# Attention and a gated feed-forward on eight cores: three score buffers instead of two, one bank for each other use, and a new order of TensorE's work

## The chip, the cores and the metric

The kernel runs on all 8 cores of one Trainium2 chip; each takes one of the 8 sequences (512 tokens of 128 features), and the cores exchange nothing. The time is that of the slowest core, in microseconds of device time; lower is better. Names of the engines: PE is TensorE, ACT is ScalarE, DVE is VectorE, POOL is GpSimd, SP issues most of the DMAs.

## What is computed

Cut from the reference, per sequence:

```
xn = layernorm(x)                                   # no weights
zn = layernorm(xn) * ln_w + ln_b
q, k, v = split(zn @ W_qkv + b_qkv)                 # 16 heads of 8
attn = softmax(q @ k.T / sqrt(8))                   # 512 x 512 per head
a = xn + concat(attn @ v) @ W_proj + b_proj
xr, xk = mu * xn + (1 - mu) * (xn shifted by one token)
f = sigmoid(xr @ W_r.T) * (relu(xk @ W_k.T)**2 @ W_v.T)
out = x + a + f
```

## The kernel before

16 heads form 4 groups (NG) of 4 heads (GH). Keys come in 4 tiles of 128 (NT). A unit u is one group and one key tile (u = 4 g + kt, 16 units); a tile is one head of a unit, scores of 128 keys x 512 queries, which fill one PSUM bank. So there are 64 tiles. PSUM has 8 banks, used as `bank[:, i, :]`.

**The loop.** A step is two tiles (PAIR), so 32 steps (STEPS) in two buffers of two banks (banks 0 to 3). PE writes the two scores of a step (`scores`, L432: K is 32 rows, one group of rows for each head), ACT takes the exponential of both banks at once into `probs` (L379), and PE multiplies the four heads of a whole unit with v (`times_v`, L450), added up over the 4 key tiles of a group in one bank. In this text that is PV(u). v carries ones, so the same product gives the denominators. There is no maximum; the exponent is shifted by a constant, and a branch to an exact form (not taken here) covers denominators out of range. When a group is done, DVE turns the bank into `o_T` (`heads`, L656), takes the reciprocal and fills `msa`. The first unit is done in four parts, by halves of the queries (`scores_by_halves`, L415, Exps at L369), the last unit's four tiles are exponentiated by halves of the queries (L389), and its PVs too (LAST_PV).

**The order of PE** is written out: after step s (from 3, every second) comes the PV of the unit (s - LAG) / 2, and after the steps in the table AFTER_STEP half a job: `qk` (q and k of groups 2 and 3, L456), `xn_t` (transposes of xn, L477, not split), `ffn_r`, `ffn_v` (L460) and `ffn_k` (L489). Every engine works through its queue in order; a semaphore wait at an instruction holds back all behind it. A step s waits for the Exp of step s - 2, which frees its banks.

**The other banks.** J = 4 and 5: the jobs, alternately, the first k product, v's product, and the last step's scores (which therefore wait for `s_ffn`). O = 6 and 7: the sums of the groups alternately, the first q products and the later half of the first k product.

**DVE** makes q and k in fp16 pairs (`k_high`, `k_low`, `stack`), v (L706), xn, then the rows of the second pair out of the qk product (`second_rows`, L636), both `second_stacks` (groups 2 and 3), xn_T, mix_t, mixed (L734), then heads(0), k_relu, heads(1), ffn, heads(2) and the end. **ACT** computes the gate (a tanh of ffn_r's product, L383) after the Exp of step 19 (GATE_STEP).

Of the kernel before, what the change touches and what calls it, by code (L numbers as in the profile page):

```python
# [13 lines left out]
P = 128  # L14
# [11 lines left out]
UNITS = NG * NT  # L26
PAIR = 2
PAIRS = GH // PAIR
STEPS = UNITS * PAIRS
LAG = 3  # L30
SLOTS = 4
# [13 lines left out]
FIRST = 2 * PAIRS  # L45
# [9 lines left out]
    1: ("qk", 0), 2: ("qk", 1), 10: ("xn_t", 0), 14: ("ffn_r", 0), 16: ("ffn_k", 0), 18: ("ffn_k", 1), 19: ("ffn_r", 1),  # L55
    22: ("ffn_v", 0), 24: ("ffn_v", 1),
}
GATE_STEP = 19
FIRST_KEYS = (0, 1, 2)


def build(nc, z, w_all, cols, rows, out):
    with ExitStack() as ctx:
# [43 lines left out]
        probs = sb("probs", [P, SLOTS, GH, T])  # L107
# [31 lines left out]
        S, J, O = 0, 4, 6  # L139
        Q0 = (O, O + 1)  # L140
        K0 = (J, O)
        ZN_BANK = (J, J + 1)
        V_BANK = J + 1
        JOB_BANK = {"qk": J, "xn_t": J + 1, "ffn_r": J, "ffn_k": J + 1, "ffn_v": J}
        LAST_PV = (O + 1, O)

        Y_PARTS = ((S, range(HTILES)),) + tuple((S + 1 + n, range(t, t + 1)) for n, t in enumerate(range(HTILES, NT)))
        COUNT_BANK = J

# [192 lines left out]
        def _(act):  # L342
# [22 lines left out]
            for n in range(FIRST):  # L365
                i, pair = divmod(n, PAIRS)
                first = step_banks(pair)[0]
                act.wait_ge(s_scores, n + 1)
                nc.scalar.activation(probs[:, 0, PAIR * pair:PAIR * (pair + 1), half(i)],  # L369
                                     bank[:, first:first + PAIR, half(i)], ACT.Exp, scale=EXP_SCALE, bias=-SHIFT)\  # L370
                    .then_inc(s_probs, 1)
            for s in range(PAIRS, STEPS - PAIRS):
                u, pair = divmod(s, PAIRS)
                heads = slice(PAIR * pair, PAIR * (pair + 1))
                first = step_banks(s)[0]
                if u >= SLOTS:
                    act.wait_ge(s_pv, pv_done(u - SLOTS))
                act.wait_ge(s_scores, step_done(s))
                nc.scalar.activation(probs[:, u % SLOTS, heads, :], bank[:, first:first + PAIR, :], ACT.Exp,  # L379
                                     scale=EXP_SCALE, bias=-SHIFT).then_inc(s_probs, 1)  # L380
                if s == GATE_STEP:
                    act.wait_ge(s_r_ps, 1)
                    nc.scalar.activation(gate[:, :], bank[:, JOB_BANK["ffn_r"], :], ACT.Tanh, scale=0.5)\  # L383
                        .then_inc(s_gate, 1)
            u = UNITS - 1
            act.wait_ge(s_pv, pv_done(u - SLOTS))
            act.wait_ge(s_scores, step_done(STEPS - 1))
            for i in range(2):
                nc.scalar.activation(  # L389
                    probs[:, u % SLOTS, :, half(i)], bank[:, J - PAIR:J + PAIR, half(i)], ACT.Exp, scale=EXP_SCALE,  # L390
                    bias=-SHIFT).then_inc(s_probs, 1)

            again = again_if_needed(act)
            with act.If_ne(again, 0):
                for e in range(H):
                    act.wait_ge(s_x_max, 2 * e + 2)
                    for qt in range(NT):
                        nc.scalar.activation(probs[:, 0, qt, :], bank[:, S + qt, :], ACT.Exp, scale=SCALE,
                                             bias=x_bias[:, qt:qt + 1], accum_out=x_den[:, qt:qt + 1])\
                            .then_inc(s_x_probs, 1)  # L400
# [3 lines left out]
        def _(pe):  # L404
            def scores_by_halves(i, pair):

                if pair == 0:
                    pe.wait_ge(s_q_st, i + 1)
                    pe.wait_ge(s_k_st, 1)
                if i:  # L410
                    pe.wait_ge(s_probs, pair + 1)
                for n, at in enumerate(step_banks(pair)):
                    j = PAIR * pair + n
                    own = slice(CW * j, CW * (j + 1))
                    mm = nc.tensor.matmul(bank[:, at, half(i)], k_st[own, 0, tile(0)], q_st[own, 0, half(i)], start=True,  # L415
                                          stop=True)
                mm.then_inc(s_scores, 1)

            def scores(s):
                u, pair = divmod(s, PAIRS)  # L420
                g, kt = divmod(u, NT)
                if pair == 0 and (g > 0 and kt == 0 or u in FIRST_KEYS):
                    pe.wait_ge(s_q_st, g + 2)
                    pe.wait_ge(s_k_st, FIRST_KEYS.index(u) + 1 if g == 0 else len(FIRST_KEYS) + g)
                if s == STEPS - 1:
                    pe.wait_ge(s_ffn, 1)
                else:
                    pe.wait_ge(s_probs, step_done(s - PAIRS))
                for i, at in enumerate(step_banks(s)):
                    j = PAIR * pair + i  # L430
                    own = slice(CW * j, CW * (j + 1))
                    mm = nc.tensor.matmul(bank[:, at, :], k_st[own, g, tile(kt)], q_st[own, g, :], start=True, stop=True)  # L432
                mm.then_inc(s_scores, 1)

            def times_v(u):
                g, kt = divmod(u, NT)
                if u == 0:
                    pe.wait_ge(s_v, 1)
                    pe.wait_ge(s_k_pair, 3)
                if kt == 0 and g >= 2:  # L440
                    pe.wait_ge(s_o, 3 if g == NG - 1 else g - 1)
                if g < NG - 1:
# [20 lines left out]
            def job(name, part):  # L463
                at = JOB_BANK[name]
                tiles = range(part * HTILES, (part + 1) * HTILES)
                if name == "qk":
                    if part == 0:
                        pe.wait_ge(s_w_second, 2)
                        pe.wait_ge(s_k_pair, 2)
                    mm = project(w_second[:, :], part, at, half(part))  # L470
                    if part == 1:
                        mm.then_inc(s_qk_ps, 1)
                elif name == "xn_t":
                    pe.wait_ge(s_xn, NT)
                    pe.wait_ge(s_v, 1)
                    for t in range(NT):
                        mm = nc.tensor.transpose(bank[:, at, tile(t)], xn[:, t, :], ident[:, :])  # L477
                    mm.then_inc(s_xn_ps, 1)
                elif name == "ffn_r":
                    if part == 0:  # L480
                        pe.wait_ge(s_mix, 4)
                        pe.wait_ge(s_qk_rows, 2 * PAIR_G)
                    mm = by_tokens(at, mixed[:, 0, :], w_rT, tiles, part * HTILES)
                    if part == 1:
                        mm.then_inc(s_r_ps, 1)
                elif name == "ffn_k":
                    if part == 0:
                        pe.wait_ge(s_xn_T, 2)
                    mm = nc.tensor.matmul(bank[:, at, half(part)], w_kT, mixed[:, 1, half(part)], start=True, stop=True)  # L489
                    if part == 1:  # L490
                        mm.then_inc(s_k_ffn, 1)
                elif name == "ffn_v":
                    if part == 0:
                        pe.wait_ge(s_act, 1)
                        pe.wait_ge(s_gate, 1)
                    mm = by_tokens(at, k_act, w_vT, tiles, part * HTILES)
                    if part == 1:
                        mm.then_inc(s_v_ffn, 1)

            def warm_up(times):  # L500
                zeros = nc.const_aps.tensor(0.0, [P, P])
                for i in range(times):
                    nc.tensor.matmul(bank[:, S + PAIR + i % PAIR, 0:P], zeros, zeros, start=True, stop=True)  # L503
# [31 lines left out]
            for pair in range(PAIRS):  # L535
                scores_by_halves(0, pair)

            first_k(1)
            for pair in range(PAIRS):
                scores_by_halves(1, pair)  # L540
            job(*AFTER_STEP[PAIRS - 1])

            for s in range(PAIRS, STEPS):
                scores(s)
                if s >= LAG and (s - LAG) % PAIRS == 0:
                    times_v((s - LAG) // PAIRS)
# [303 lines left out]
```

## Time and profile before

| | us |
|---|---|
| median of 3 runs (52.75 to 52.84) | 52.82 |
| the profiled execution | 52.76 |
| its span on the slowest core, core 2 (the cores: 50.0 to 51.0) | 51.0 |
| PE matmul busy, 312 instructions | 42.9 (84%) |
| ACT busy, 42 instructions | 35.4 (70%) |
| DVE busy, 91 instructions | 28.3 (56%) |

The span is the part from the first to the last instruction; some 1.8 us of the time lie around it. Busy time of PE is not PE at its peak, since matmuls overlap. In rows of a timeline, the first column is the start in us from the span's start, the second the length, then engine, line, operation, output <- inputs with shapes, the count, and in brackets the idle time ahead of it with what ended it.

### The profile page before, as it was taken

Reading aid. Unit: us, or ns where it says so; the run is one execution under the profiler, and the core shown is the slowest. Engines: PE = TensorE matmul, PEld = TensorE weight load, DVE = VectorE, ACT = ScalarE, POOL = GpSimd, SP = SyncE. Lnnn points to the kernel's source line nnn. Section 1 sums busy time; section 2 is a strip of 40 time slices with the busy share of each in tenths; the row PEclk is TensorE's granted clock in tenths of the full one; section 3 lists DMA queues with packets and bytes.
Section 4 is the critical chain, followed back from the end, with each engine's and each line's share of the span. In section 5 each row is a group of like instructions: output and inputs, shape, how many; then the busy total and the mean of one; then the engine's idle time right before and its main releaser. Section 6 shows DMA issues by size and latency. Waiting matters only on the chain.

```text
span 51.0 us, 872 instructions; the slowest of 8 cores (50.0 to 51.0 us)
## 1 busy us (share of the span) xinstructions
PE 42.9 (84%) x312; PEld 19.8 (39%) x312; DVE 28.3 (56%) x91; ACT 35.4 (70%) x42; POOL 9.6 (19%) x21
## 2 busy tenths in 40 slices
PE   2999977977999598999589999979999788972810
PEld 2999957934311111412061331505161322412500
DVE  0049800799999998998990007700039700059850
ACT  0900336749797999997967979599997999950000
POOL 3965991000009910000000001600000000000000
PEclk9999999999999999999999999999999999999999
DMA  0482680000000000000000000000000000000032
GB/s 0 118 143 59 135 210 7 0 0 0 0 0 19 0 0 0 0 0 0 0 0 0 0 0 0 0 0 0 0 13 6 0 0 0 0 0 0 0 128 78
DMA packets 1156, 1.17 MB, mean 23 GB/s; under 512 B 256, under 2 KB 1024, under 8 KB 1152
## 3 DMA queue, kind: packets, MB, share of 16 engines
q1 hardware_dynamic: 1008, 1.11, 9.0%
q8 instruction: 2, 0.03, 0.2%
q10 hardware_dynamic: 144, 0.01, 0.2%
q14 instruction: 2, 0.02, 0.1%
HBM read 0.86 MB, written 0.26 MB: 22 GB/s over the span
## 4 chain that ended last, share of the span: by engine, by line
PE 43%; DVE 38%; ACT 9%; issue 6%; DVEq 0%; ACTq 0%
PE bank L450 13%; PE bank L503 12%; ACT probs L379 7%; PE bank L432 6%; PE bank L460 6%; DVE rows_qk L636 5%; DVE mixed L734 3%; DVE q_st L649 3%; PE bank L489 2%; DVE k_st L652 2%; PE bank L456 2%; DVE q_hi L646 2%; DVE k_hi L619 2%; DVE k_st L630 2%; DVE xn L605 2%
## 5 line engine op out<-in xcount | busy, mean ns | idle before, releaser
L379 ACT ACTIVATE probs<-bank 128x1024 f32<-128x1024 f32 x28 | 27.0, 1026 | 2.3 <-PE bank L432 2.1
L450 PE MATMUL bank<-probs,v_sb 128*32 128x512 f32 (+1 forms) x160 | 17.2, 517 | 0.8 <-DVE o_T L656 0.3
L432 PE MATMUL bank<-q_st,k_st 32*128 32x512 f16 x60 | 10.4, 384 | 1.1 <-ACT probs L379 0.8
L432 PEld LDWEIGHTS bank<-q_st,k_st 32*128 32x128 f16 x60 | 2.6, 90 | 14.5 <-ACT probs L379 9.0
L503 PE MATMUL bank<-const-float32-0.0 128*128 128x128 f32 x26 | 5.9, 427 | 1.0 <-PEq L843 1.0
L503 PEld LDWEIGHTS bank<-const-float32-0.0 128*128 128x128 f32 x26 | 5.6, 331 | 0.9 <-issue 0.9
L450 PEld LDWEIGHTS bank<-probs,v_sb 128*32 128x32 f32 x160 | 3.5, 108 | 5.8 <-issue 2.7
L338 POOL TENSOR_TENSOR k_act<-k_relu 128x512 f32<-128x512 f32 x1 | 1.0, 1041 | 13.6 <-DVE k_relu L738 13.6
L743 DVE SCALAR_TENSOR_TENSOR ffn<-gate,bank 128x512 f32<-128x512 f32 x1 | 0.7, 689 | 5.0 <-PE bank L460 5.0
L753 DVE STREAM_TRANSPOSE o_T<-bank 128x256 f32<-128x256 f32 x2 | 0.9, 450 | 4.6 <-PE bank L450 4.6
L738 DVE TENSOR_SCALAR k_relu<-bank 128x512 f32<-128x512 f32 x1 | 0.7, 692 | 4.1 <-PE bank L489 4.1
L369 ACT ACTIVATE probs<-bank 128x512 f32<-128x512 f32 x4 | 2.1, 594 | 0.9 <-PE bank L415 0.9
L673 DVE BATCH_NORM_STATS2 bn<-z_sb 128x6 f32<-128x128 f32 x4 | 1.0, 285 | 3.2 <-DMA z_sb<-z 3.2
L456 PE MATMUL bank<-zn_T,w_first 128*128 128x256 f32 x8 | 2.2, 401 | 0.6 <-ACT zn_T L350 0.6
L619 DVE TENSOR_SCALAR k_hi<-bank,col_sb 128x128 f16<-128x128 f32 (+1 forms) x3 | 1.2, 389 | 2.8 <-PE bank L456 2.8
L333 POOL TENSOR_TENSOR y_part<-z_sb,xn 128x512 f32<-128x512 f32 x1 | 1.3, 1281 | 7.5 <-DVE xn L605 7.5
L636 DVE STREAM_SHUFFLE rows_qk<-bank 128x512 int32<-128x512 int32 x4 | 2.7, 739 | 0.0
L346 ACT ACTIVATE w_first<-w_sb 128x128 f32<-128x128 f32 x2 | 0.5, 300 | 3.1 <-DMA w_sb<-w_all 3.1
L460 PE MATMUL bank<-w_sb,msa_T 128*128 128x128 f32 x8 | 1.4, 300 | 1.0 <-DVE msa_T L758 0.9
L656 DVE STREAM_TRANSPOSE o_T<-bank 128x512 f32<-128x512 f32 x3 | 2.1, 707 | 0.0
L346 ACT ACT_TABLE_LOAD x1 | 1.3, 1283 | 1.1 <-PEq L843 1.1
L460 PE MATMUL bank<-w_sb,mixed 128*128 128x128 f32 x8 | 1.4, 300 | 0.7 <-DVE mixed L734 0.7
(70 smaller groups left out, 50.5 us busy)
## 6 DMA issues: line engine op xcount, KB each, us to landing
w_sb<-w_all SPq DMA_DIRECT2D x1, 320.0 KB, 3.5
z_sb<-z SPq DMA_DIRECT2D x2, 128.0 KB, 2.7
out<-y_sb SPq DMA_DIRECT2D x2, 128.0 KB, 1.7
w_sb<-w_all SPq DMA_DIRECT2D x1, 128.0 KB, 3.9
row_sb<-rows SPq DMA_DIRECT2D x1, 128.0 KB, 4.0
col_sb<-cols ACTq DMA_DIRECT2D x1, 5.5 KB, 2.6
```

The lines of the kernel that those rows point to most:

```text
L346: nc.scalar.activation(*first_weights(x), ACT.Copy, scale=GROW).then_inc(s_w_first, 1)
L369: nc.scalar.activation(probs[:, 0, PAIR * pair:PAIR * (pair + 1), half(i)], bank[:, first:first + PAIR, half(i)], ACT.Exp, scale=EXP_SCALE ...
L379: nc.scalar.activation(probs[:, u % SLOTS, heads, :], bank[:, first:first + PAIR, :], ACT.Exp, scale=EXP_SCALE, bias=-SHIFT).then_inc(s_pr ...
L432: mm = nc.tensor.matmul(bank[:, at, :], k_st[own, g, tile(kt)], q_st[own, g, :], start=True, stop=True)
L450: mm = nc.tensor.matmul(bank[CW * j:CW * (j + 1), at, 0:tokens.stop - tokens.start], v_sb[:, kt, GH * g + j, :], probs[:, u % SLOTS, j, to ...
L456: return nc.tensor.matmul(bank[:, at, to], w, zn_T[:, half(i)], start=True, stop=True)
L460: mm = nc.tensor.matmul(bank[:, at, tile(to0 + n)], of[:, tile(t)], w, start=True, stop=True)
L503: nc.tensor.matmul(bank[:, S + PAIR + i % PAIR, 0:P], zeros, zeros, start=True, stop=True)
L619: nc.vector.tensor_scalar(k_hi[:, a:b], k_keys(a, b), low, None, ALU.mult).then_inc(s_k_hi, 1)
L636: nc.vector.stream_shuffle(rows_qk[:, g2, x, :].bitcast(I32), bank[:, JOB_BANK["qk"], :].bitcast(I32), rows_from).then_inc(s_qk_rows, 1)
L649: nc.vector.scalar_tensor_tensor(q_st[:, g, :], q_rows, bias, q_hi[:, :], ALU.add, ALU.subtract)\
L656: nc.vector.transpose(o_T[:, g % 2, :, :].rearrange("p b c -> p (b c)"), bank[:, O + g % 2, :])\
```

## The change

- **Score buffers.** Six banks (0 to 5) in three buffers of two, in the order 0, 4, 2 (BUFFER_OF), so step m waits for the Exp of step m - 3. The first unit is three parts (FIRST_PARTS): all four heads of the first half of the queries, then two heads and two heads of the second half. The other 60 tiles are 30 steps, counted from 1. The last two steps are exchanged, so that their four tiles lie in banks 2 to 5.
- **One bank O (6)** for all PVs and for v's product, **one bank J (7)** for all jobs, the first k products (the second waits until the first is read), and the first half of the last group's PV. The first PV of each next group waits until DVE has turned the last group out of O.
- **Slots of probabilities**: 20 single tiles instead of 4 units (16 tiles).
- **The order**: AFTER_STEP now holds the PVs too, and jobs are whole. ffn_k comes ahead of ffn_r and is one matmul of 512 columns. On DVE, v stands ahead of the second half of k, heads(0) ahead of xn_T, and the second `second_stacks` behind mixed.

```
 AFTER_STEP = {
-    1: ("qk", 0), 2: ("qk", 1), 10: ("xn_t", 0), 14: ("ffn_r", 0), 16: ("ffn_k", 0), 18: ("ffn_k", 1), 19: ("ffn_r", 1),
-    22: ("ffn_v", 0), 24: ("ffn_v", 1),
+    2: (0,), 3: ("qk",), 5: (1,), 7: (2,), 9: (3,), 10: ("xn_t",), 12: (4,), 13: (5,), 15: (6,), 16: ("ffn_k",), 17: (7,),
+    19: (8,), 20: ("ffn_r",), 21: (9,), 22: ("ffn_v",), 23: (10,), 25: (11,), 27: (12,), 29: (13,), 30: (14, 15),
 }
 GATE_STEP = 19
+FIRST_PARTS = ((0, range(0, GH), 0), (GH, range(0, 2), 1), (2, range(2, GH), 1))
+BUFFER_OF = (0, 4, 2)
...
+            def scores(m):
+                pe.wait_ge(s_probs, FIRST + m - BUFFERS)
...
+                if g < NG - 1:
+                    halves = ((O, slice(0, T)),)
...
+                    if kt == 0 and at == O and g > 0:
+                        pe.wait_ge(s_o, g)
+                    if kt == 0 and at == J:
+                        pe.wait_ge(s_ffn, 1)
...
+            first_scores(0)
+            first_scores(1)
+            pe.wait_ge(s_k_pair, 2)
             first_k(1)
-            for pair in range(PAIRS):
-                scores_by_halves(1, pair)
-            job(*AFTER_STEP[PAIRS - 1])
+            first_scores(2)
...
-            for g2 in range(PAIR_G):
-                second_stacks(g2)
+            second_stacks(0)
+            heads(0)
...
-            heads(0)
+            second_stacks(1)
```

PE, from the first scores to the first PVs. Before (L415 and L432 are scores, L456 the products first_k and qk, L450 a PV):

```order
L415 MATMUL bank<-q_st,k_st 128x256 x3
L456 MATMUL bank<-zn_T,w_first 128x256 [waits zn_T_halves_done]
L415 MATMUL bank<-q_st,k_st 128x256 [waits probs_ready,k_stacks_done,q_stacks_done]
L415 MATMUL bank<-q_st,k_st 128x256
L415 MATMUL bank<-q_st,k_st 128x256 [waits probs_ready]
L415 MATMUL bank<-q_st,k_st 128x256
L456 MATMUL bank<-zn_T,w_second 128x256 [waits k_pairs_done,weights_of_second_pair_done]
L432 MATMUL bank<-q_st,k_st 128x512 [waits probs_ready,k_stacks_done,q_stacks_done]
L432 MATMUL bank<-q_st,k_st 128x512
L456 MATMUL bank<-zn_T,w_second 128x256
L432 MATMUL bank<-q_st,k_st 128x512 [waits probs_ready]
```

The same place of the changed kernel, where L414 and L427 are scores, L452 first_k and qk, L446 a PV:

```order
L414 MATMUL bank<-q_st,k_st 128x256 [waits q_stacks_done]
L414 MATMUL bank<-q_st,k_st 128x256
L452 MATMUL bank<-zn_T,w_first 128x256 [waits zn_T_halves_done,k_pairs_done]
L414 MATMUL bank<-q_st,k_st 128x256 [waits probs_ready,q_stacks_done]
L414 MATMUL bank<-q_st,k_st 128x256
L427 MATMUL bank<-q_st,k_st 128x512 [waits k_stacks_done,q_stacks_done,probs_ready]
...
L446 MATMUL bank<-probs,v_sb 32x512 [waits probs_ready,v_done]
L446 MATMUL bank<-probs,v_sb 32x512 x3
L427 MATMUL bank<-q_st,k_st 128x512 [waits k_stacks_done,q_stacks_done,probs_ready]
L427 MATMUL bank<-q_st,k_st 128x512
L452 MATMUL bank<-zn_T,w_second 128x256 [waits k_pairs_done,weights_of_second_pair_done]
L452 MATMUL bank<-zn_T,w_second 128x256
```

first_k(1) moved behind two more scores and gained a wait, and both halves of qk moved behind PV(0) and step 3.

PE around ffn_k, in the changed kernel (L475 is ffn_k; before, its halves stood after steps 16 and 18):

```order
L475 MATMUL bank<-mixed,w_sb 128x512 [waits mix_steps_done,xn_T_done]
L427 MATMUL bank<-q_st,k_st 128x512 [waits probs_ready]
L427 MATMUL bank<-q_st,k_st 128x512
L446 MATMUL bank<-probs,v_sb 32x512 [waits probs_ready]
L446 MATMUL bank<-probs,v_sb 32x512 x3
L427 MATMUL bank<-q_st,k_st 128x512 [waits probs_ready]
L427 MATMUL bank<-q_st,k_st 128x512
L427 MATMUL bank<-q_st,k_st 128x512 [waits probs_ready]
L427 MATMUL bank<-q_st,k_st 128x512
L446 MATMUL bank<-probs,v_sb 32x512 [waits probs_ready,heads_turned]
```

The PV with the wait for `heads_turned` is PV(8); two steps stand side by side ahead of it, and ffn_r, which stood here in halves, comes after step 20.

DVE, from the second `second_stacks` of before to the turn of heads(0) (L656):

```order
L652 TENSOR_TENSOR k_st<-rows_qk,k_hi 128x512 [waits k_high_parts_done]
L723 COPY xn_T<-bank 128x512 [waits xn_turned]
L724 COPY xn_T<-bank 128x127
L730 TENSOR_SCALAR mix_t<-xn_T,one_minus_mu 128x512 [waits xn_T_done,bias_of_q_and_mu_steps_done,constants_set]
L730 TENSOR_SCALAR mix_t<-xn_T,one_minus_mu 128x512
L734 SCALAR_TENSOR_TENSOR mixed<-xn_T,col_sb,mix_t 128x512 [waits mix_steps_done] x2
L656 STREAM_TRANSPOSE o_T<-bank 128x512 [waits pv_products_done]
```

In the changed kernel, from the first of the two (L637 is the turn of heads(0), L627 starts the second `second_stacks`):

```order
L633 TENSOR_TENSOR k_st<-rows_qk,k_hi 128x512 [waits k_high_parts_done]
L637 STREAM_TRANSPOSE o_T<-bank 128x512 [waits pv_products_done]
L645 RECIPROCAL r_den<-o_T 128x16 [waits heads_turned]
L647 TENSOR_TENSOR msa<-o_T,r_den 128x16x8 [waits r_den_done]
L703 COPY xn_T<-bank 128x512 [waits xn_turned]
L704 COPY xn_T<-bank 128x127
L710 TENSOR_SCALAR mix_t<-xn_T,one_minus_mu 128x512 [waits xn_T_done,bias_of_q_and_mu_steps_done,constants_set]
L710 TENSOR_SCALAR mix_t<-xn_T,one_minus_mu 128x512
L714 SCALAR_TENSOR_TENSOR mixed<-xn_T,col_sb,mix_t 128x512 [waits mix_steps_done] x2
L627 TENSOR_SCALAR q_hi<-rows_qk,b_q,col_sb 128x512 [waits k_stacks_done,q_stacks_done,rows_of_second_pair_done]
```

heads(0) moved ahead of xn_T, and four instructions of the second stacks moved behind mixed.

## Rows read from the trace of the kernel before

**Rows 1.** Window: length, busy (count) of PE, PEld, DVE, ACT, POOL, PEclk, DMA.

```profile
11.00:46.00 35.00, 32.12 (x254) 10.15 (x254) 20.58 (x56) 31.45 (x35) 3.59 (x3) 1.00 0.00 1
```

**Rows 2.** The waits: who waited for whom, us in total, times, longest.

```profile
PEld bank L432 <- ACT probs L379: 9.0, 14, 1.2
...
ACT probs L379 <- PE bank L432: 2.1, 7, 0.4
```

**Rows 3.** Timeline of ACT: start us, us, engine line op, count, idle before.

```profile
10.95 2.15 ACT L369 ACTIVATE probs<-bank 128x512 f32<-128x512 f32 x4 [0.87 <-PE bank L415]
13.36 1.97 ACT L379 ACTIVATE probs<-bank 128x1024 f32<-128x1024 f32 x2 [0.27 <-PE bank L432]
15.62 7.57 ACT L379 ACTIVATE probs<-bank 128x1024 f32<-128x1024 f32 x8 [0.29 <-PE bank L432]
...
26.75 1.02 ACT L379 ACTIVATE probs<-bank 128x1024 f32<-128x1024 f32 x1 [0.42 <-PE bank L432]
...
32.86 0.60 ACT L383 ACTIVATE gate<-bank 128x512 f32<-128x512 f32 x1 [0.55 <-PE bank L460]
...
39.47 3.90 ACT L379 ACTIVATE probs<-bank 128x1024 f32<-128x1024 f32 x4 [0.29 <-PE bank L432]
43.31 1.94 ACT L389 ACTIVATE probs<-bank 128x1024 f32<-128x1024 f32 x2
```

**Rows 4.** Timeline of PE, from the first scores to PV(0).

```profile
10.63 0.29 PE L415 MATMUL bank<-q_st,k_st 32*128 32x256 f16 x4 [0.26 <-DVE k_st L630]
10.85 0.70 PE L456 MATMUL bank<-zn_T,w_first 128*128 128x256 f32 x2
...
12.30 0.70 PE L456 MATMUL bank<-zn_T,w_second 128*128 128x256 f32 x2
12.93 0.39 PE L432 MATMUL bank<-q_st,k_st 32*128 32x512 f16 x2
...
14.20 1.06 PE L450 MATMUL bank<-probs,v_sb 128*32 128x512 f32 x8
15.20 0.58 PE L432 MATMUL bank<-q_st,k_st 32*128 32x512 f16 x4
```

**Rows 5.** Timeline of PE, around the jobs and at the last half of PV(15).

```profile
25.62 0.71 PE L460 MATMUL bank<-w_sb,mixed 128*128 128x128 f32 x4 [0.66 <-DVE mixed L734]
26.26 0.39 PE L432 MATMUL bank<-q_st,k_st 32*128 32x512 f16 x2
26.58 1.06 PE L450 MATMUL bank<-probs,v_sb 128*32 128x512 f32 x8
...
32.11 0.71 PE L460 MATMUL bank<-w_sb,mixed 128*128 128x128 f32 x4
32.75 0.39 PE L432 MATMUL bank<-q_st,k_st 32*128 32x512 f16 x4
...
45.30 0.64 PE L450 MATMUL bank<-probs,v_sb 128*32 128x256 f32 x8 [0.28 <-ACT probs L389]
```

**Rows 6.** Timeline of DVE, at the first instruction of each piece named.

```profile
11.24 0.28 DVE L623 TENSOR_TENSOR k_pair<-bank,k_hi 128x128 f16<-128x128 f32 x1
...
15.18 0.74 DVE L636 STREAM_SHUFFLE rows_qk<-bank 128x512 int32<-128x512 int32 x1
...
17.88 0.55 DVE L646 TENSOR_SCALAR q_hi<-rows_qk,b_q,col_sb 128x512 f16<-128x512 f32 x1
...
22.34 0.68 DVE L723 COPY xn_T<-bank 128x512 f32<-128x512 f32 x1
...
24.16 1.41 DVE L734 SCALAR_TENSOR_TENSOR mixed<-xn_T,col_sb,mix_t 128x512 f32<-128x512 f32 x2
25.48 0.71 DVE L656 STREAM_TRANSPOSE o_T<-bank 128x512 f32<-128x512 f32 x1
...
26.51 0.29 DVE L666 TENSOR_TENSOR msa<-o_T,r_den 128x128 f32<-128x128 f32 x1
...
46.01 0.45 DVE L753 STREAM_TRANSPOSE o_T<-bank 128x256 f32<-128x256 f32 x1
```

More of the change, by code:

```diff
@@ L44 @@
 WARM_UP = 13
-FIRST = 2 * PAIRS
 C_BQ, C_LNW, C_LNB, C_MU, C_LOW = 0, NG + 1, NG + 2, NG + 3, NG + 5
@@ L138, in build @@
         bank = ctx.enter_context(nc.psum_tensor("bank", [P, 8, T], F32))
[L139 to L147, printed above, removed]
+        O, J = BUFFERS * PAIR, BUFFERS * PAIR + 1
+        Q0 = (GH, GH + 1)
+        ZN_BANK = (J, O)
+        V_BANK = O
+        LAST_PV = (J, O)
+        Y_PARTS = ((PAIR, range(HTILES)),) + tuple((PAIR + 1 + n, range(t, t + 1)) for n, t in enumerate(range(HTILES, NT)))
         COUNT_BANK = J
+        XS, XJ, XO = 0, 4, 6
         s_z = [sem(f"z_half{i}_loaded") for i in range(2)]
@@ L363, in _ @@
                 q_high(i)
-            for n in range(FIRST):
-                i, pair = divmod(n, PAIRS)
-                first = step_banks(pair)[0]
+            for n, (first, heads, i) in enumerate(FIRST_PARTS):
+                at = slot(heads[0])
                 act.wait_ge(s_scores, n + 1)
-                nc.scalar.activation(probs[:, 0, PAIR * pair:PAIR * (pair + 1), half(i)],
-                                     bank[:, first:first + PAIR, half(i)], ACT.Exp, scale=EXP_SCALE, bias=-SHIFT)\
-                    .then_inc(s_probs, 1)
@@ L372, in _ @@
[L372 to L379, printed above, removed]
+                nc.scalar.activation(probs[:, at:at + len(heads), half(i)], bank[:, first:first + len(heads), half(i)],
+                                     ACT.Exp, scale=EXP_SCALE, bias=-SHIFT).then_inc(s_probs, 1)
@@ L382, in _ @@
                     act.wait_ge(s_r_ps, 1)
[L383 to L387, printed above, removed]
+                    nc.scalar.activation(gate[:, :], bank[:, J, :], ACT.Tanh, scale=0.5).then_inc(s_gate, 1)
+            first, at = step_bank(STEPS), slot(TILES - GH)
@@ L414, in scores_by_halves @@
                     own = slice(CW * j, CW * (j + 1))
-                    mm = nc.tensor.matmul(bank[:, at, half(i)], k_st[own, 0, tile(0)], q_st[own, 0, half(i)], start=True,
-                                          stop=True)
+                    mm = nc.tensor.matmul(bank[:, first + j - heads[0], half(i)], k_st[own, 0, tile(0)],
+                                          q_st[own, 0, half(i)], start=True, stop=True)
                 mm.then_inc(s_scores, 1)
[L419 to L430, printed above, removed]
+            def scores(m):
+                pe.wait_ge(s_probs, FIRST + m - BUFFERS)
+                for i, t in enumerate(step_tiles(m)):
+                    u, j = divmod(t, GH)
+                    g, kt = divmod(u, NT)
+                    if j == 0 and (g > 0 and kt == 0 or u in FIRST_KEYS):
+                        pe.wait_ge(s_q_st, g + 2)
+                        pe.wait_ge(s_k_st, FIRST_KEYS.index(u) + 1 if g == 0 else len(FIRST_KEYS) + g)
@@ L431, in scores @@
                     own = slice(CW * j, CW * (j + 1))
-                    mm = nc.tensor.matmul(bank[:, at, :], k_st[own, g, tile(kt)], q_st[own, g, :], start=True, stop=True)
+                    mm = nc.tensor.matmul(bank[:, step_bank(m) + i, :], k_st[own, g, tile(kt)], q_st[own, g, :],
+                                          start=True, stop=True)
                 mm.then_inc(s_scores, 1)
@@ L461, in by_tokens, with job @@
                 return mm
-            def job(name, part):
-                at = JOB_BANK[name]
-                tiles = range(part * HTILES, (part + 1) * HTILES)
+            def job(name):
                 if name == "qk":
[L467 to L472, printed above, removed]
+                    pe.wait_ge(s_w_second, 2)
+                    pe.wait_ge(s_k_pair, len(FIRST_KEYS))
+                    for i in range(2):
+                        mm = project(w_second[:, :], i, J, half(i))
+                    mm.then_inc(s_qk_ps, 1)
@@ L479, in job @@
                 elif name == "ffn_r":
[L480 to L491, printed above, removed]
-                elif name == "ffn_v":
[L493 to L498, printed above, removed]
+                    pe.wait_ge(s_relu, 1)
```

145 lines of the change are left out of this document (79 added, 66 removed).

## The prediction

> **What bounds the kernel now.** Read in this order. The windows from 11 to 46 us, where all sixteen heads are scored, exponentiated and multiplied, show PE busy for 32.12 us and ACT for 31.45 us of 35 at a granted clock of 1.00 [rows 1]. The two engines carry nearly the same load, so neither is far ahead of the other, and each stands a little: the waits name 9.0 us of weight loads held until an Exp is done, and only 2.1 us of Exps held for scores [rows 2]. The ACT timeline shows where. Exps run back to back (eight in 7.57 us, each 1.03 long, so a new one every 0.935 us; four in 3.90 give 0.958; I take 0.945), and between such trains stand short waits such as the 0.42 us at 26.75 and the one of 0.55 before the gate [rows 3]. From the first Exp of two whole banks at 13.36 to the last two at 43.31 are 29.95 us, while 28 Exps of 0.945 and a gate of 0.5 make 26.95: the waits, each with the 0.08 us by which back-to-back Exps overlap, cost 3.0 us [rows 3].
>
> The PE timelines give prices. A score step (two matmuls) costs 0.32 us before the next form may start (26.26 to 26.58), a product of probabilities with v, here PV(u) for unit u, 1.00 us (14.20 to 15.20), half a job 0.64 us (32.11 to 32.75) [rows 4, 5]. From PE's start on a step to the Exp's start pass 0.49 us (26.26 to 26.75) [rows 3, 5]. From an Exp's end to PE's start 0.05 us (45.25 to 45.30), so 1.08 us from its start [rows 3, 5].
>
> **The start.** The first unit's first half becomes one Exp over four banks, in place of two. Its four matmuls took 0.29 us from 10.63 [rows 4]; so it starts at 11.02 instead of the first of two at 10.95. Then come two Exps at 0.52 and 0.59 us (four made 2.15) [rows 3]. The later key product first_k(1) moves from 10.85 behind the end of the key subtraction, 11.24 + 0.28 = 11.52 [rows 4, 6], since J is one bank now; it holds PE from 11.57 to 12.20 and then releases the third part of the scores. It delays the third Exp to 12.48, which costs nothing, as the second ends its turn then: 11.02 + 0.94 + 0.52. That Exp ends at 13.07. The first full step is already scored, because a third buffer is free, and its Exp starts at 13.00 instead of 13.36: 0.36 us earlier.
>
> **The chain of the new order.** I follow PE's and ACT's queues with these prices, PE in its written order, a step m held until the Exp of step m-3. PE is the later one at most places. v must be ready for PV(0): its DVE instruction is now the second behind the key subtraction at 11.24 [rows 6], so it ends well before. Step 3 needs the key stack that comes three DVE instructions behind first_k(1), which ends at 12.27; at 0.28 to 0.71 us each [rows 6] that is 13.6 or so, and PV(0) covers it until 14.12. The sum, stage by stage:
>
> - 13.12, PE free to start PV(0). PV(0) 1.00, step 3 0.32, the whole qk job 1.26: 15.70. Before, qk was split around a step. Step 4's Exp starts 0.49 later, at 16.19; ACT could have at 15.83, so a stall of 0.36 stays.
> - ACT leads: eight Exps to that of step 12, 7.56, at 23.75; end and release 1.08: step 15 starts at 24.83.
> - PE leads: step 15, PV(6), step 16, ffn_k, step 17, PV(7): 3 x 0.32 + 2 x 1.00 + 1.26 = 4.22, to 29.05.
> - PV(8) starts group 2 in the one O bank and needs the DVE turn of group 1 out of it: 0.14 until DVE starts, 0.71 for the turn, 0.04 back: 0.89, to 29.94 [rows 6]. (0.07 of it is the overhang of PV(7)'s last matmul.) Before, groups alternated between two banks and this was hidden. Steps 18 and 19 cover 0.3 of it, so PE stands for 0.55.
> - PE leads: PV(8), step 20, ffn_r, step 21, PV(9), step 22, ffn_v, step 23, PV(10): 3 x 1.00 + 4 x 0.32 + 2 x 1.28 = 6.84, to 36.78. Step 24's Exp 0.49 later, 37.27.
> - ACT leads: six Exps to the last, 5.67, 42.94; end and release 1.08: 44.02 for the last half of PV(15).
>
> In the trace that half starts at 45.30 [rows 5], so 1.28 us go. Behind it the end is unchanged: the second turn of DVE starts 0.07 after that half (46.01) [rows 6], and the first half is ready early enough.
>
> Three places beside the chain. **The gate** follows the Exp of step 19 on ACT, but ffn_r now stands behind step 20. By the walk ACT is ready at 31.5 and ffn_r's product at 32.7: a wait of 1.2 us, longer than the 0.55 of before [rows 3]. Exps 20 to 23 are queued behind it. They end their starts at 36.02, and PE's step 24 allows an Exp only at 37.27, so this is covered by PE's own lateness, with 0.3 us to spare. Only if PE got faster would it cost. **DVE**: the qk product lands at 15.76, after DVE is free for it at 15.18 [rows 6]; so 0.58 us later. Four shuffles 2.70 (to 17.88 before), half of the second stacks 2.23 (half of 17.88 to 22.34), heads(0) 1.3 (25.48 to 26.80), xn_T and mixed 3.23 (22.34 to 25.57): mixed ends at 25.2, and ffn_k wants it at 26.5 [rows 6]. Before, PE stood 0.66 us for the same tile [rows 5]; now the cover is 1.2 us. The turn of heads(0) ends at 21.4, PV(4) comes at 22.3. **The probabilities' slots** grow from 16 to 20 tiles; each Exp's PV is done at least an Exp earlier, cost nothing.
>
> **Adjacent steps.** Where steps 2n and 2n+1 stand side by side and neither waits, they use four different row groups: four matmuls held PE for 0.39 us at 32.75, as two did at 26.26 [rows 5]. With two buffers the second of the two nearly always waited for an Exp; with three it mostly waits no longer. I price such pairs at 0.32 in all. Should each cost 0.64, the chain gains only near its end, where steps 24 to 30 follow PE, some 0.2 us.
>
> **What has no row.** ffn_k becomes one fp32 matmul of 512 columns. The halves cost 0.63 each (12.93 less 12.30) [rows 4]; two of them give 1.26, which I take, since the 128-column products cost half of a 256-column one. If one instruction saved as much as a third, 0.2 us would come off each whole; upward I see at most 0.1. With 13 Exps on the chain, 0.935 or 0.958 moves the sum by 0.15 each way. Together: 51.1 to 51.9.
>
> **The sum.** The profiled execution took 52.76 us, close to the median of 52.82. 52.76 - 1.28 = 51.5.
>
> **The rivals.**
> (a) The third buffer takes all of ACT's waits away: the first full Exp at 13.00, 28 Exps and the gate 26.95, so the last two start at 39.95 instead of 43.31, and the time is 49.4. For it speaks that the waits are short and follow PE's 1.00 us pieces. Against it: PE's load is as large, and its order of work leaves no 2 us of lead. The Trainium skill, page "Perfetto Trace Analysis", section "Identifying Performance Opportunities", says consistent bubbles can mean too little PSUM; read strictly, the two banks added would fill ACT, for the 49.4 just worked out. That the trace has such bubbles speaks for it; that PE is busy 32.12 of the 35 us speaks against [rows 1]. 10%, half of it only partly, between 50.5 and 51.
> (b) The change doesn't do what it says: PE is never ahead, the third buffer stays unused, whole jobs stall ACT as much as halves did, and only the 0.36 us of the start are kept: 52.4. For it: four stalls by whole jobs in my own walk. 14%.
> (c) The start's gain too is taken back, by the turn for PV(8) on one O bank in place of two: 52.8. 6%.
> (d) Slower: J's chain through DVE. In one bank, qk, xn_t, ffn_k, ffn_r, ffn_v must each be read by DVE before the next, and heads(0) now stands ahead of mixed. ffn_k waits for mixed with step 17 and PV(7) queued behind it on PE, and ACT behind those. The cover is 1.2 us; each us beyond costs one. From 2.5 us of lateness the kernel is slower, and at 3 it takes 53.3. For it: the pieces of DVE shown from 11.24 to 26.51 carry no wait, so DVE has no slack of its own there [rows 6], and the changed order adds heads(0) in front. Against: 1.2 us of cover. 10%.
>
> **How the numbers follow.** 60% for the chain as walked, 51.5 with 51.1 to 51.9 as its own range. 10% (a), 14% (b), 6% (c), 10% (d). A measurement can tell about 0.2%. Faster 0.84, same 0.06, slower 0.10. The range takes in (b) and the partial form of (a): 50.5 to 52.5 holds 60 + 14 + 5, about 80%.
>
> **What would show it.** Right: the first two-bank Exp about 0.4 us earlier; an Exp wait of about 0.3 before step 4's; a wait of about 1.2 before the gate that moves nothing; PE's v products of group 2 held some 0.55 us by the DVE turn; PE nearly unbroken from there to step 24; Exps unbroken at the end; the last half of PV(15) near 44.0. Wrong: PE waiting for mixed at ffn_k, adjacent steps in 0.64 us, a whole ffn_k far from 1.26, or the gate's wait carried on to the last Exp.

## The result and the profile after

| | before | changed |
|---|---|---|
| median, us | 52.78 (52.70 to 52.84) | 52.25 (52.11 to 52.28) |
| ratio to before | | 0.989, interval 0.987 to 0.992 |
| profiled execution, us | 52.76 | 52.22 |
| spans of the 8 cores, us | 50.0 to 51.0 | 47.5 to 50.4 |

Faster by 1.1% where 2.5% were forecast: 0.5 us in place of 1.3. Ratios here and below leave out executions over 1.5% above the fastest of their kernel, and those in which one die was over 1% longer than the other at a lower clock; the times given are medians of all. The list of cores shows that two things are hidden in the small gain. Columns: core, span, mean granted TensorE clock.

```profile
core 0: 47.8 us, clock 1.000
core 1: 50.4 us, clock 0.966
core 2: 47.5 us, clock 1.000
core 3: 48.9 us, clock 0.992
...
core 6: 50.3 us, clock 0.966
core 7: 48.0 us, clock 0.981
```

Five cores gained 2.4 to 3.5 us, well beyond the forecast, and core 3 gained 1.2. Cores 1 and 6 gained next to nothing (50.0 and 50.7 before), and the slowest core is the time. The windows of core 1, and under them those of core 0 (length; busy time and count of PE, PEld, DVE, ACT, POOL; granted clock; DMA), show where they part:

```profile
12.00:14.00 2.00, 1.61 (x16) 0.40 (x15) 1.92 (x9) 1.91 (x4) 0.00 (x0) 0.97 0.00 0
14.00:16.00 2.00, 2.00 (x11) 0.61 (x5) 1.43 (x6) 1.58 (x3) 0.42 (x1) 0.50 0.00 0
16.00:18.00 2.00, 2.00 (x12) 0.93 (x14) 0.51 (x2) 0.73 (x2) 1.92 (x2) 0.68 0.03 8
```

```profile
12.00:14.00 2.00, 1.70 (x12) 0.63 (x13) 1.96 (x11) 2.00 (x4) 0.00 (x0) 1.00 0.00 0
14.00:16.00 2.00, 2.00 (x16) 0.58 (x14) 1.53 (x6) 1.79 (x2) 1.45 (x2) 1.00 0.00 0
16.00:18.00 2.00, 1.90 (x18) 0.44 (x14) 1.96 (x7) 2.00 (x4) 1.12 (x1) 1.00 0.05 12
```

From 14 to 16 us PE of core 1 is granted 0.50 of its clock: 1.2 GHz in place of 2.4. Both cores' work is the same. Below, a core that "fell" is one whose clock did this. Where there is no trace, it is read from a mean clock of 0.966 or less: the seven fallen cores in the three profiled executions that have any are at 0.965 or 0.966. Means of 0.98 or 0.99 are something else, half clock in the last us behind the loop (core 7: 1.00 from 11 to 46 us, 0.50 from 47 to 48). By this reading 2, 6, 5 and 3 of the 8 cores fell in the four executions, never none. Before, PEclk was 1.00 all through the loop [rows 1], and in 33 executions of the kernel before, run beside the variants below, no core has a mean under 0.978.

What PE did ahead of it, in the timeline of core 1 (start, length, then as before, the idle time in brackets):

```profile
10.73 0.29 PE L414 MATMUL bank<-q_st,k_st 32*128 32x256 f16 x4 [0.26 <-DVE k_st L611]
11.50 0.28 PE L414 MATMUL bank<-q_st,k_st 32*128 32x256 f16 x2 [0.48 <-DVE q_st L611]
11.71 0.70 PE L452 MATMUL bank<-zn_T,w_first 128*128 128x256 f32 x2
12.34 0.28 PE L414 MATMUL bank<-q_st,k_st 32*128 32x256 f16 x2
12.36 0.66 PE L427 MATMUL bank<-q_st,k_st 32*128 32x512 f16 x4
13.41 1.53 PE L446 MATMUL bank<-probs,v_sb 128*32 128x512 f32 x8 [0.39 <-ACT probs L374]
14.87 0.61 PE L427 MATMUL bank<-q_st,k_st 32*128 32x512 f16 x2
15.41 2.04 PE L452 MATMUL bank<-zn_T,w_second 128*128 128x256 f32 x4
17.38 0.40 PE L427 MATMUL bank<-q_st,k_st 32*128 32x512 f16 x4
```

Before, PE stood 0.26 us in front of the first scores and went straight on with first_k(1) [rows 4]. Now it stands 0.26, 0.48 and 0.39 us within 3 us; first_k(1) no longer fills the second, and PV(0), early now, must wait for the first Exps. The qk job then takes 2.0 us, 1.07 on core 0. Every core has these three waits, and only some fall. Which ones is not all chance: the seven fallen cores in profiled executions (this one, fill_elsewhere and r_first_only below) sent their first scores at 10.26 us or later, and of the seventeen others only core 3 here did so (10.77). Core 0 sent them at 9.62. Coming late is not enough by itself: in fill_first below six cores were at 10.32 to 10.74, and none fell. Why late cores are the ones is open.

ACT of core 1, then of core 0, from the first Exp to the last two:

```profile
11.06 2.20 ACT L374 ACTIVATE probs<-bank 128x1024 f32<-128x1024 f32 x3 [0.88 <-PE bank L414]
13.16 1.93 ACT L381 ACTIVATE probs<-bank 128x1024 f32<-128x1024 f32 x2
15.52 1.02 ACT L381 ACTIVATE probs<-bank 128x1024 f32<-128x1024 f32 x1 [0.42 <-PE bank L427]
17.81 14.85 ACT L381 ACTIVATE probs<-bank 128x1024 f32<-128x1024 f32 x16 [1.27 <-PE bank L427]
...
42.80 1.94 ACT L390 ACTIVATE probs<-bank 128x1024 f32<-128x1024 f32 x2
```

```profile
9.96 2.20 ACT L374 ACTIVATE probs<-bank 128x1024 f32<-128x1024 f32 x3 [0.89 <-PE bank L414]
12.06 2.85 ACT L381 ACTIVATE probs<-bank 128x1024 f32<-128x1024 f32 x3
15.12 14.85 ACT L381 ACTIVATE probs<-bank 128x1024 f32<-128x1024 f32 x16 [0.21 <-PE bank L427]
30.95 0.60 ACT L385 ACTIVATE gate<-bank 128x512 f32<-128x512 f32 x1 [0.99 <-PE bank L456]
31.45 3.77 ACT L381 ACTIVATE probs<-bank 128x1024 f32<-128x1024 f32 x4
35.38 4.69 ACT L381 ACTIVATE probs<-bank 128x1024 f32<-128x1024 f32 x5 [0.17 <-PE bank L427]
40.10 1.94 ACT L390 ACTIVATE probs<-bank 128x1024 f32<-128x1024 f32 x2
```

From the first Exp to the last two: 32.36 us before (43.31 less 10.95 [rows 3]), 30.14 on core 0 and 31.74 on core 1. So the new order and buffers are worth 2.2 us, and the fallen clock takes 1.6 of them back, all of it ahead of 17.81: 0.42 and 1.27 us of waits where core 0 had 0.21. From there the two cores' trains are alike. The other 1.1 us between the spans of cores 1 and 0 are no cost of the clock: core 1 starts its first Exp that much later (11.06 against 9.96).

### The profile page after: what moved, and what is told of

Read it like the earlier page. It is cut to its first block, busy times and chain, and to the rows that moved or that the text cites. A ratio compares the mean times of both kernels' runs of the same rounds, so it can differ in the third digit from the quotient of the medians.

```text
span 50.4 us, 868 instructions; the slowest of 8 cores (47.5 to 50.4 us)
## 1 busy us (share of the span) xinstructions
PE 43.1 (85%) x310; PEld 19.9 (39%) x310; DVE 28.5 (57%) x91; ACT 34.6 (69%) x41; POOL 9.6 (19%) x21
## 4 chain that ended last, share of the span: by engine, by line
PE 58%; ACT 18%; DVE 13%; issue 7%; DVEq 0%; ACTq 0%
PE bank L446 21%; ACT probs L381 15%; PE bank L487 12%; PE bank L427 9%; PE bank L452 7%; PE bank L456 5%; PE bank L475 2%; DVE o_T L733 2%; DVE msa_T L738 2%; DVE q_pair L592 2%; DVE o_T L637 1%; ACT probs L374 1%; ACT zn_T L356 1%; DVE k_hi L600 1%; DVE y_sb L751 1%
## 5 line engine op out<-in xcount | busy, mean ns | idle before, releaser
L381 ACT ACTIVATE probs<-bank 128x1024 f32<-128x1024 f32 x28 | 26.3, 1060 | 1.9 <-PE bank L427 1.9
L446 PE MATMUL bank<-probs,v_sb 128*32 128x512 f32 (+1 forms) x160 | 17.7, 529 | 1.3 <-DVE o_T L637 0.5
L427 PE MATMUL bank<-q_st,k_st 32*128 32x512 f16 x60 | 10.0, 392 | 0.4
L427 PEld LDWEIGHTS bank<-q_st,k_st 32*128 32x128 f16 x60 | 2.6, 91 | 14.8 <-ACT probs L381 11.0
L446 PEld LDWEIGHTS bank<-probs,v_sb 128*32 128x32 f32 x160 | 3.5, 108 | 6.4 <-issue 3.1
L637 DVE STREAM_TRANSPOSE o_T<-bank 128x512 f32<-128x512 f32 x3 | 2.1, 715 | 1.8 <-PE bank L446 1.8
L374 ACT ACTIVATE probs<-bank 128x512 f32<-128x512 f32 (+1 forms) x3 | 2.1, 738 | 1.0 <-PE bank L414 0.9
L452 PE MATMUL bank<-zn_T,w_first 128*128 128x256 f32 x8 | 2.2, 401 | 0.6 <-ACT zn_T L356 0.6
L456 PE MATMUL bank<-w_sb,msa_T 128*128 128x128 f32 x8 | 1.4, 300 | 1.0 <-DVE msa_T L738 0.9
L452 PE MATMUL bank<-zn_T,w_second 128*128 128x256 f32 x4 | 2.0, 666 | 0.0
L356 ACT ACTIVATE zn_T<-bank,col_sb 128x256 f32<-128x256 f32 x2 | 1.0, 560 | 1.4 <-PE bank L497 1.4
```

Source lines behind the costliest of these rows:

```text
L374: nc.scalar.activation(probs[:, at:at + len(heads), half(i)], bank[:, first:first + len(heads), half(i)], ACT.Exp, scale=EXP_SCALE, bias=- ...
L381: nc.scalar.activation(probs[:, at:at + PAIR, :], bank[:, first:first + PAIR, :], ACT.Exp, scale=EXP_SCALE, bias=-SHIFT).then_inc(s_probs, 1)
L427: mm = nc.tensor.matmul(bank[:, step_bank(m) + i, :], k_st[own, g, tile(kt)], q_st[own, g, :], start=True, stop=True)
L452: return nc.tensor.matmul(bank[:, at, to], w, zn_T[:, half(i)], start=True, stop=True)
L456: mm = nc.tensor.matmul(bank[:, at, tile(to0 + n)], of[:, tile(t)], w, start=True, stop=True)
L637: nc.vector.transpose(o_T[:, g % 2, :, :].rearrange("p b c -> p (b c)"), bank[:, O, :])\
```

## The experiments

In all of them the time is compared with runs of the kernel before on the same chip.

**Filling PE's idle time.** Two fillers, each writing only what is written again or overwritten later. "First" computes two of v's four tiles a second time, in the 0.48 us; "second" multiplies zeros into the O bank, which PV(0) then starts anew, in the 0.39 us.

```diff
-            by_tokens(V_BANK, zn_T, w_v, range(NT), 0).then_inc(s_v_ps, 1)
+            by_tokens(V_BANK, zn_T, w_v, range(NT), 0)
             first_scores(0)
+            by_tokens(V_BANK, zn_T, w_v, range(HTILES), 0).then_inc(s_v_ps, 1)
...
                 if u == 0:
                     pe.wait_ge(s_v, 1)
+                    zeros = nc.const_aps.tensor(0.0, [P, P])
+                    nc.tensor.matmul(bank[:, O, 0:P], zeros, zeros, start=True, stop=True)
```

Both: 

> The changed kernel with PE's two new idle stretches at the start filled: two of v's four tiles are computed a second time behind the first scores, and one 128-column product of zeros goes into the O bank ahead of PV(0). Theory A (the granted clock falls to half in some cores at 14 us because PE stood idle three times, 0.26, 0.49 and 0.39 us, just before): every core keeps 1.00 in the score loop, spans 47.5 to 49 us on all cores, time near 50.0 us, 2.2 us below the changed kernel. Theory B (the clock falls because of PE's load after that point or by chance, not because of the idle time): some cores still fall to a mean clock of 0.966 with spans of 50 us, time 52.2 us.

Measured: 50.56 us, ratio 0.958 (0.955 to 0.960). No core fell in five executions: all eight of the profiled one have a clock of 1.00 from 11 to 41 us, and so have those of fill_first and fill_second.

The first alone: 

> Only the first idle stretch (0.49 us, waiting for the second half of q) is filled, by computing two tiles of v again; 0.26 and 0.39 us stay. Theory A in its form that the sum of the idle time decides: the fall becomes rare or is gone, time 50.0 to 51. Form that the last stretch ahead of PV(0) decides: unchanged, some cores at 0.966, 52.2 us. Theory B: 52.2 us.

Measured: 50.70, ratio 0.958 (0.954 to 0.963), no core fell in four executions. The wait ahead of PV(0) grew a little, from 0.39 to 0.48 us:

```profile
13.51 1.07 PE L446 MATMUL bank<-probs,v_sb 128*32 128x512 f32 x8 [0.48 <-ACT probs L374]
```

The second alone: 

> Only the second idle stretch (0.39 us ahead of PV(0)) is shortened to some 0.13 us, by one product of zeros; 0.26 and 0.49 us stay. Theory A in its form that the sum decides: less often a fallen clock, but with 8 cores still one or more in most executions, time 50 to 52. Form that this stretch decides: no fall, 50.0 us. Theory B: 52.2 us.

Measured: 50.39, ratio 0.956 (0.953 to 0.959), no core fell in four executions. Each filler is enough by itself, and with either the waits listed come to 0.74 us in place of 1.13 (0.26 + 0.48 both times). So neither "the last stretch decides" nor "rare but still there" was right, and theory B is out. Its PE at the place, where the wait of 0.39 us is no longer listed:

```profile
12.06 0.66 PE L427 MATMUL bank<-q_st,k_st 32*128 32x512 f16 x4
12.65 0.49 PE L436 MATMUL bank<-const-float32-0.0 128*128 128x128 f32 x2
13.07 1.07 PE L448 MATMUL bank<-probs,v_sb 128*32 128x512 f32 x8
```

So one product of zeros (two PE instructions, 0.49 us in its row) is worth 1.9 us (52.25 less 50.39).

**The filler where nothing is idle**, ahead of the qk job:

```diff
                     pe.wait_ge(s_k_pair, len(FIRST_KEYS))
+                    zeros = nc.const_aps.tensor(0.0, [P, P])
+                    nc.tensor.matmul(bank[:, J, 0:P], zeros, zeros, start=True, stop=True)
                     for i in range(2):
```

> The changed kernel with the same product of zeros as in fill_second, but ahead of the qk job, where PE has no idle time to fill; the 0.26, 0.49 and 0.39 us of idle time stay. Theory (the filler helps because it takes idle time from PE): the clock still falls in some cores of every execution, mean 0.966, and the time is 52.2 to 52.5 us. Rival (any more work on PE near the start of the loop does it, or the placement of instructions): no fall, 50.5 us.

Measured: 52.39 us; in each of twelve executions one to five cores were at 0.966. But this filler comes too late to settle the matter. On core 1, which fell, the clock is under 1.00 already between 12 and 14 us, and the filler starts at 15.42:

```profile
12.00:14.00 2.00, 1.61 (x15) 0.39 (x14) 1.92 (x9) 1.91 (x4) 0.00 (x0) 0.85 0.00 0
...
15.42 0.79 PE L464 MATMUL bank<-const-float32-0.0 128*128 128x128 f32 x2
```

The run shows that one more instruction in the program is not enough. The rival that the same work ahead of the fall would do it outside a wait too was not run. That idle time is the cause rests on the other side of the test, where a wait alone is added.

**The other way round: idle time into the kernel before.** Only the wait that the change put ahead of first_k(1):

```diff
+            pe.wait_ge(s_k_pair, 2)
             first_k(1)
```

> The kernel before with one wait more, the one that the change put ahead of the later half of the first k product (until the earlier half is read). PE then stands about 0.5 us behind the first scores, where it worked, and first_k(1) comes 0.7 us later; its banks and order stay. Theory (idle time of PE just ahead of the score loop makes the clock fall): in most executions some cores fall to half clock for some us near 14 us, mean clock 0.966, and the time is 54 us or more. Rival (the fall belongs to the changed order or to three buffers): the clock stays at 1.00 in the loop and the time is 53.0 to 53.5, by the delay alone.

Its PE, with 0.67 us of waiting in front of first_k(1) (the profile puts it down to ACT, but the wait added is the one for DVE's `k_pair`):

```profile
10.50 0.29 PE L415 MATMUL bank<-q_st,k_st 32*128 32x256 f16 x4 [0.26 <-DVE k_st L631]
11.46 0.70 PE L456 MATMUL bank<-zn_T,w_first 128*128 128x256 f32 x2 [0.67 <-ACT probs L369]
12.09 0.29 PE L415 MATMUL bank<-q_st,k_st 32*128 32x256 f16 x4
```

Measured: in five of ten executions no core fell, 52.9 to 53.3 us (ratio 1.008, 1.005 to 1.011, for these alone). In the other five one or two cores, not a whole die, were at 0.956 to 0.959 with spans of 52.3 to 52.5 us, and the time was 54.1 to 54.3. The kernel before has none such in 33 executions. So a fall comes into the old order and the old banks too, when nothing but a wait is added, though less often than "most executions". Where in the kernel it came can't be seen, since the trace is of an execution without one; the means and spans alone speak for it.

With the gap filled by the same two tiles of v: 

> before_gap (half of its executions had a core at 0.957 and 54.2 us, the others 53.2) with its 0.67 us of idle time filled by two tiles of v computed again. Theory: no core falls any more; all executions at 53.0 to 53.3 us. Rival (the fall there comes from something else than the idle time): about half of them stay at 54.2.

Measured: 53.55 us (53.50 to 53.67), no core fell in four executions. The filler itself costs here: 0.36 us over the 53.19 of before_gap's five executions without a fall, and 0.25 above the range I expected. The fall is gone. Four executions against five of ten are not much by themselves; with the other fillers they agree.

**Two buffers instead of three**, both fillers in, order and single banks kept:

```diff
-BUFFERS = 3
+BUFFERS = 2
-BUFFER_OF = (0, 4, 2)
+BUFFER_OF = (4, 2)
-        O, J = BUFFERS * PAIR, BUFFERS * PAIR + 1
+        O, J = 6, 7
```

> Both idle stretches filled, and the score buffers cut back to two (banks 4 and 5, then 2 and 3); the order, the one O bank and the one J bank stay. Theory: the third buffer carries the gain in the loop, since the Exps ran without a wait from step 4 to 19; with two buffers the waits between Exps come back at each PV and at each whole job (1.1 us), so from the first Exp to the last two it takes some 34 us instead of 30.1, more than the 32.4 of the kernel before; time near 54 us. Rival (the order and the side by side steps carry it): within 0.5 us of the variant with three buffers.

Measured: 53.86 us, ratio 1.021 (1.018 to 1.024), 3.3 us more than with three. From the first Exp to the last two 33.38 us. The waits stand at the whole jobs and at the Exps behind PVs:

```profile
10.85 1.51 ACT L374 ACTIVATE probs<-bank 128x1024 f32<-128x1024 f32 x2 [0.89 <-PE bank L414]
...
15.36 1.02 ACT L381 ACTIVATE probs<-bank 128x1024 f32<-128x1024 f32 x1 [0.39 <-PE bank L427]
16.74 9.54 ACT L381 ACTIVATE probs<-bank 128x1024 f32<-128x1024 f32 x10 [0.36 <-PE bank L427]
...
44.23 1.94 ACT L390 ACTIVATE probs<-bank 128x1024 f32<-128x1024 f32 x2 [0.85 <-PE bank L427]
```

Without the third buffer the gain is gone and the new order is slower than the kernel before. Three buffers with the old order were not run, so how much the third buffer is worth without the new order is open.

**Jobs in halves again.** As fill_second, every job split around a score step:

```diff
-    2: (0,), 3: ("qk",), 5: (1,), ...
+    2: (0,), 3: ("qk0",), 4: ("qk1",), 5: (1,), ...
-    16: ("ffn_k",), 17: (7,), ... 20: ("ffn_r",), 21: (9,), 22: ("ffn_v",), 23: (10,),
+    16: ("ffn_k0",), 17: ("ffn_k1", 7), ... 20: ("ffn_r0",), 21: ("ffn_r1", 9), 22: ("ffn_v0",), 23: ("ffn_v1", 10),
```

> As in fill_second, but every job of PE in two halves with a score step between, as in the kernel before. Theory (I priced whole jobs at two halves, 1.26 to 1.28 us, and they took 1.07 to 1.09): each split costs PE 0.2 us again, and steps 4 and 5 no longer run side by side; three splits lie on the stretch that PE leads, so 0.5 us more, 50.9, while step 4's scores come 0.4 us sooner and its Exp waits no longer. Rival (PE has slack for it): 50.4 or 0.2 us less.

Measured: 50.96 us, ratio 0.966 (0.963 to 0.969), 0.6 more. The gate's wait grew to 1.51 us, and the Exps behind it ran without a pause.

**The gate one step later.** As fill_second, `GATE_STEP = 20`.

> The changed kernel with one product of zeros ahead of PV(0) (as in fill_second, 50.39 us), and the gate one step later, behind the Exp of step 20, so that ACT does an Exp in the 0.99 us in which it waited. Theory: PE is the one that is late there, without a pause from PV(8) to step 24, so step 24's scores come no sooner: the idle time of ACT moves to its Exps of steps 23 and 24, 0.5 to 0.9 us in all, and the time stays within 0.2 us of 50.4. Rival (the gate's wait is on the path): 0.8 us less, 49.6.

Measured: 50.55 us, ratio 0.960 (0.956 to 0.963). The 0.99 us before the gate are gone and come back behind it, 0.19 + 0.39 + 0.29:

```profile
31.68 0.60 ACT L385 ACTIVATE gate<-bank 128x512 f32<-128x512 f32 x1
32.17 1.02 ACT L381 ACTIVATE probs<-bank 128x1024 f32<-128x1024 f32 x1
33.38 1.02 ACT L381 ACTIVATE probs<-bank 128x1024 f32<-128x1024 f32 x1 [0.19 <-PE bank L427]
34.79 1.02 ACT L381 ACTIVATE probs<-bank 128x1024 f32<-128x1024 f32 x1 [0.39 <-PE bank L427]
36.10 4.69 ACT L381 ACTIVATE probs<-bank 128x1024 f32<-128x1024 f32 x5 [0.29 <-PE bank L427]
```

**ffn_r ahead of PV(8)**, into the wait for the DVE turn:

```diff
-    19: (8,), 20: ("ffn_r",), 21: (9,), 
+    19: ("ffn_r",), 20: (8,), 21: (9,),
```

> As in fill_second, but ffn_r goes ahead of PV(8), behind step 19, and PV(8) behind step 20. Theory: ffn_r (1.1 us) fills the 0.51 us in which PE stood for the DVE turn of group 1, all of PE's work up to step 24 comes 0.5 us earlier, and the gate's wait is gone since its product is done 2 us sooner; but ACT can then give at most the 0.17 us of its wait before step 24's Exp and the 0.99 before the gate, which PE's 0.5 allows in part: 0.5 us less, 49.9. Rival (PE's standing there is covered): 50.4.

Measured: 49.86 us, ratio 0.944 (0.940 to 0.949), 0.53 less than fill_second. ffn_r follows the scores at once, and PV(8) at 30.02 has no wait:

```profile
28.61 1.16 PE L458 MATMUL bank<-w_sb,mixed 128*128 128x128 f32 x8
...
30.02 1.06 PE L448 MATMUL bank<-probs,v_sb 128*32 128x512 f32 x8
```

Without the filler:

> The changed kernel with ffn_r ahead of PV(8) and no filler. Theory (the fall of the clock and the order in the middle are two separate costs that add up): 0.5 us less than the changed kernel, 51.7 us, cores at 0.966 near 14 us in every execution. Rival (a core whose clock fell has its PE behind anyway, so that the turn is hidden): 52.2 us.

Measured: 51.59 us, ratio 0.980 (0.971 to 0.988), again with one to four cores at 0.966 or below in each of seven executions. That is 0.66 less than the changed kernel, where the same step gave 0.53 with the filler in: the two costs are separate and add up.

**qk behind step 4** on top of it (`3: ("qk",)` becomes `4: ("qk",)`), the best version found:

> As second_r_first (49.86 us), with the whole qk job moved from behind step 3 to behind step 4. Theory (the 0.17 us for which ACT waits ahead of the Exp of step 4 is on the path, as ACT leads from there): this wait goes, 0.1 to 0.2 us less, 49.7. Rival (the rows of the second pair come 0.3 us later to DVE, or step 5 becomes the late one): unchanged or 0.3 us more.

Measured: 49.52 us, ratio 0.939 (0.932 to 0.946), which rests on three executions of 49.32 to 49.66; the fourth, the profiled one, took 50.18. In it the first nineteen full Exps form one train, 17.59 us. The step below second_r_first is 0.3 us, and the two intervals overlap, so the sign of this last step is not sure. Against the kernel before it is 6% faster, the changed kernel as given 1.1%.

## Why the prediction was right or wrong

**The start, wrong, and this is what spoiled the size.** The step was: first_k(1) "holds PE from 11.57 to 12.20 ... which costs nothing". For the Exps that was so. But my walk put a constant price on every PE instruction and never asked what the moved product left behind: PE standing 0.48 us behind the first scores and 0.39 ahead of PV(0). Both could have been worked out from my own numbers, since first_k(1) was put at 11.57 and the scores ahead of it at 10.63 to 10.92; the granted clock was read in one row, over 11 to 46 us, and taken as given. No rival named it. In its place: some cores' clock falls to 1.2 GHz at 14 us and the slowest core loses 1.6 us in the loop, 1.9 in the time. That filling either wait takes the fall away is shown, 0 of 64 cores against 16 of 32; that idle time brings it on is supported by before_gap, in half of its executions. The range of 50.5 to 52.5 holds the result only because it took in rival (b), whose 52.4 is near 52.25 by luck: its mechanism, a third buffer that stays unused, did not happen. The Trainium skill, page "TensorE: Matmul & The Clock Gate", section "A second HAM failure mode: psum-queue depth-cycling", says that short idle times between groups of matmuls, repeated often enough, make the clock go down and up; the trace agrees as far as one fall and one return, behind 1.13 us of waits in three pieces. I had not weighed that rule.

**The chain at full clock, right in kind, too small.** Forecast 1.28 us, measured 2.39 (52.78 less 50.39, fill_second). The mis-sized terms, on core 0 of the changed kernel:

```profile
13.62 1.13 PE L452 MATMUL bank<-zn_T,w_second 128*128 128x256 f32 x4
14.69 0.39 PE L427 MATMUL bank<-q_st,k_st 32*128 32x512 f16 x4
...
25.16 1.12 PE L475 MATMUL bank<-mixed,w_sb 128*128 128x512 f32 x2
26.22 0.39 PE L427 MATMUL bank<-q_st,k_st 32*128 32x512 f16 x2
...
28.44 1.06 PE L446 MATMUL bank<-probs,v_sb 128*32 128x512 f32 x8 [0.51 <-DVE o_T L637]
...
34.89 0.39 PE L427 MATMUL bank<-q_st,k_st 32*128 32x512 f16 x4
```

- A whole job costs 1.07 (qk), 1.06 (ffn_k), 1.09 and 1.10 (ffn_r, ffn_v: 29.76 to 30.85, 32.48 to 33.58), priced 1.26 and 1.28 as two halves. Four jobs, 0.76 us. So a half costs about 0.1 us more than half of a whole; that it pays this at the turn to another form is my reading, and no run takes it apart. In the range I allowed a saving for one instruction only. The halves experiment, 0.6 us more, bears the prices out.
- An Exp in an unbroken train takes 0.92 us (14.85 for 16 with the last 1.03 long), not 0.945. The trains of [rows 3] held waits too short to be listed: inside the one of six at 33.35, single starts are at 33.35, 34.25, 35.16, 36.06, 37.19, so 0.91 and once 1.13. 14 Exps of the sum (not 13, as said beside the range), 0.35 us.
- Against it, PV(0) starts 2.34 us after the first Exp, not 2.10: 0.24.

From first Exp to the last half of PV(15) that makes 33.00 forecast (44.02 less 11.02), less 0.76, less 0.35, plus 0.24: 32.13; core 0 has 32.14 (42.10 less 9.96). That it closes to 0.01 is luck in part: up to step 24 the corrected sum is 0.11 us too long (25.04 from the first Exp; measured 34.89 less 9.96), and behind it 0.12 too short.

**Right, point by point:** the first two-bank Exp 2.10 us after the first of all instead of 2.41 (forecast 1.98 instead of 2.41); a wait ahead of step 4's Exp (0.21; forecast about 0.3); the gate's wait of about 1 us, covered by PE's lateness (shown by second_gate20); PE standing for the DVE turn at PV(8) (0.51; forecast 0.55), on the path (shown by second_r_first); four matmuls of neighbouring steps for the price of two (34.89 above); no wait for mixed at ffn_k. Rivals (b), (c) and (d) did not happen in their mechanisms: the third buffer was used (with it taken away the kernel is slower than before), the turn for PV(8) took back 0.5 us and not the whole gain, and ffn_k did not wait for mixed. Rival (a) was half true: ACT's waits fell from 3.0 us to 1.6 by the same count (0.21 + 0.99 + 0.17, each with 0.08) and not to none.

## What to carry to other kernels

When a walk through the queues moves an instruction of TensorE, list what idle time it leaves and not only whom it delays; short waits just ahead of a dense stretch can cost more than their length through the clock, on some cores, and the slowest sets the time. Read the granted clock for each core and each 2 us before explaining a small gain: here 2.4 us had been won and 1.9 lost. A cheap matmul put into the wait, its result overwritten, brings it back; before the change useful work, first_k(1), stood there.

## What I had not expected of the hardware

- With 1.13 us of idle time in three waits within 3 us, the clock of 16 of 32 core executions fell to half; with one product of zeros in one of the waits, 0 of 32.
- The same program with the same waits falls on some cores and not on others, and on different ones each time; seven of seven fallen cores in traces had come to their first scores at 10.26 us or later, and one of seventeen others.
- A full fp32 matmul pair of 256 columns with a score step between costs 0.64 us each, back to back 0.53; one of 512 columns 1.06.
